# Three early weight matrices, each loaded by one DMA of whole rows instead of column pieces

## The edit

Own_q, value 0 and key 0 are each loaded by one DMA with one semaphore. What waits for a piece now waits for the matrix: `raw_landed` gives the one semaphore for every chunk. For own_q the piece was a chunk (2 KB of each row), for value 0 two chunks (4 KB), for key 0 the columns of two heads in every chunk (four runs of 1 KB in each row). Order and place of the loads stay.

```diff
-LOADS = {("own_kv", 0): 1, ("own_q", 0): 4, ("value", 0): 2, ("key", 0): 2}
+LOADS = {("own_kv", 0): 1, ("own_q", 0): 1, ("value", 0): 1, ("key", 0): 1}
 EARLY = [NUMBER[m] for m in LOADS]
...
                     kind, g = MATRICES[m]
-                    if MATRICES[m] == ("key", 0):
-                        by_head = lambda t: t.rearrange("p (c n) -> p c n", c=DC)
-                        for n, landed in enumerate(s_early[m]):
-                            sp.dma_start(by_head(raw[:, slot(m), :])[:, :, COLS[n]], by_head(d[kind][g])[:, :, COLS[n]]).then_inc(landed, 16)
-                    elif m in EARLY:
-                        w = width(m) // len(s_early[m])
-                        for n, landed in enumerate(s_early[m]):
-                            sp.dma_start(raw[:, slot(m), n * w:(n + 1) * w], d[kind][g][:, n * w:(n + 1) * w]).then_inc(landed, 16)
+                    if m in EARLY:
+                        sp.dma_start(raw[:, slot(m), 0:width(m)], d[kind][g]).then_inc(s_early[m][0], 16)
                     else:
                         sp.dma_start(raw[:, slot(m), 0:width(m)], d[kind][g]).then_inc(s_raw[slot(m)], 16)
```

## The computation

```python
def _L0_attn_ref(x, w_qkv, w_o):                 # 32 heads of 16, 8 key/value heads
    qkv = x @ w_qkv                              # own_q: 512 x 512; own_kv: 512 x 256
    ...
    probs = jax.nn.softmax(scores, axis=-1)
    out = jnp.einsum('bhst,bhtd->bhsd', probs, values)
    return out.transpose(0, 2, 1, 3).reshape(bs, seq, N_HEADS * HEAD_DIM) @ w_o

def _L0_xattn_ref(hidden_states, key_value_states, attention_mask, position_bias, ln_weight, w_q, w_k, w_v, w_out):
    x = _rmsnorm(hidden_states, ln_weight)       # 32 heads of 128
    h_q = (x @ w_q.T).reshape(b, lq, H, DH)
    h_k = (key_value_states @ w_k.T).reshape(b, lk, H, DH)
    h_v = (key_value_states @ w_v.T).reshape(b, lk, H, DH)
    score = jnp.einsum('bqhd,bkhd->bhqk', h_q, h_k) + position_bias[None]
    ...
    return hidden_states + attn @ w_out.T

x = x + _L0_attn_ref(_layernorm(x), w_qkv, w_o)
x = x + _L0_xattn_ref(_layernorm(x), ctx, mask, position_bias, ln_weight, w_q, w_k, w_v, w_out)
x = x + jnp.einsum('bsi,oi->bso', _layernorm(x), jnp.sum(alphas * bases, axis=0))
```

## The kernel as it stood

| | |
|---|---|
| measured time, median of 3 runs | 163.61 us (163.46 to 163.66) |
| span of the profiled execution, slowest core | 161.2 us (cores: 158.6 to 161.2) |
| TensorE busy | 154.7 us (96%) |
| VectorE, ScalarE busy | 119.9 us (74%), 82.3 us (51%) |
| loaded and stored by DMA | 40.60 MB, mean 252 GB/s |
| chain that ended last | TensorE 79%, DMA 10%, issue of DMAs 4%, VectorE 4% |
| granted TensorE clock | 1.000 on the slowest core |

### One profiled run, no edit

How to read it: one execution, slowest core, us unless ns; L and a number is a source line. 1 busy time by engine, 2 the same in 40 slices (tenths; PEclk the granted TensorE clock), 3 DMA queues, 4 the chain that set the end, 5 groups by cost and what they waited for, 6 DMA issues and landing times.

```text
span 161.2 us, 2926 instructions; the slowest of 8 cores (158.6 to 161.2 us)
## 1 busy us (share of the span) xinstructions
PE 154.7 (96%) x1131; PEld 135.8 (84%) x1131; DVE 119.9 (74%) x196; ACT 82.3 (51%) x209; POOL 4.5 (3%) x14
## 2 busy tenths in 40 slices
PE   7999799999999999999999999999999999999993
PEld 7853487988677798999898998898999999997892
DVE  1345144888897997976879979977979796788972
ACT  3104208868995902439283079291057564769210
POOL 2300000000000012000000000000000000000010
PEclk9999999999999999999999999999999999999999
DMA  5999999999999999999999999999978910000001
GB/s 158 108 372 263 327 333 331 327 305 348 320 312 323 355 331 311 274 316 343 352 328 349 318 281 366 342 344 307 340 258 258 348 59 0 0 0 0 0 4 65
DMA packets 10957, 40.60 MB, mean 252 GB/s; under 512 B 1344, under 2 KB 4672, under 8 KB 6976
## 3 DMA queue, kind: packets, MB, share of 16 engines
q1 hardware_dynamic: 10944, 40.42, 77.2%
HBM read 40.15 MB, written 0.26 MB: 251 GB/s over the span
## 4 chain that ended last, share of the span: by engine, by line
PE 79%; DMA 10%; SPq 4%; DVE 4%; issue 1%; DVEq 0%
PE psum L800 32%; DMA raw<-in_key 10%; PE psum L778 9%; PE psum L779 8%; PE psum L780 8%; PE psum L763 5%; PE psum L949 5%; PE psum L987 4%; SPq L269 2%; PE psum L842 1%; SPq L265 1%; PE psum L860 1%; DVE probsT L519 1%; SPq L288 1%; DVE probs L511 1%
## 5 line engine op out<-in xcount | busy, mean ns | idle before, releaser
L490 DVE TENSOR_TENSOR split_lo<-raw,split_hi 128x1024 fp32r<-128x1024 f32 x32 | 37.9, 1216 | 1.8 <-ACT split_hi L340 1.7
L340 ACT ACTIVATE split_hi<-raw 128x1024 fp32r<-128x1024 f32 x32 | 32.3, 1047 | 0.0
L800 PE MATMUL psum<-ctx,raw 128*128 128x128 f32 x256 | 31.0, 276 | 1.2 <-DMA raw<-in_key 1.2
L800 PEld LDWEIGHTS psum<-ctx,raw 128*128 128x128 f32 x256 | 29.7, 192 | 2.0 <-DMA raw<-in_key 1.0
L800 PE MATMUL psum<-xT,raw 128*128 128x128 f32 x256 | 29.9, 275 | 0.0
L800 PEld LDWEIGHTS psum<-xT,raw 128*128 128x128 f32 x256 | 29.4, 192 | 0.2
L372 ACT ACTIVATE xprobs<-xprobs,xnmax 128x128 f32<-128x128 f32 x32 | 12.5, 391 | 30.0 <-DVE xnmax L539 30.0
L349 ACT ACTIVATE probs<-probs,nmax 128x128 f32<-128x128 f32 x32 | 12.4, 389 | 7.6 <-DVE nmax L513 7.5
L511 DVE TENSOR_TENSOR probs<-psum,causal 128x512 f32<-128x512 f32 x8 | 5.5, 687 | 9.7 <-PE psum L842 9.7
L778 PE MATMUL psum<-split_hi,head_hi 128*128 128x512 f32 x28 | 12.3, 438 | 0.0
L778 PE MATMUL psum<-split_hi,cT_hi 128*128 128x512 f32 x28 | 12.1, 431 | 0.0
(11 more groups left out here) (132 smaller groups left out, 231.2 us busy)
## 6 DMA issues: line engine op xcount, KB each, us to landing
raw<-in_query SPq DMA_DIRECT2D x8, 1024.0 KB, 11.0
raw<-in_out SPq DMA_DIRECT2D x8, 1024.0 KB, 10.0
raw<-in_key SPq DMA_DIRECT2D x7, 1024.0 KB, 13.1
raw<-in_value SPq DMA_DIRECT2D x7, 1024.0 KB, 12.9
pos<-in_pos SPq DMA_DIRECT2D x8, 256.0 KB, 11.2
raw<-in_own_q SPq DMA_DIRECT2D x4, 256.0 KB, 8.0
raw<-in_value SPq DMA_DIRECT2D x2, 512.0 KB, 9.4
raw<-in_key SPq DMA_DIRECT2D x2, 512.0 KB, 13.1
```

The source lines that it names most:

```text
L340: nc.scalar.activation(half_of(split_hi, PLACE[m] % SPLIT, half), half_of(raw, slot(m), half), ACT.Copy).then_inc(s_hi, 1)
L490: nc.vector.tensor_tensor(half_of(split_lo, PLACE[m] % SPLIT, half), half_of(raw, slot(m), half), half_of(split_hi, PLACE[m] % SPLIT, half ...
L800: ins = nc.tensor.matmul(dst[:, h * P:(h + 1) * P], weights, rows[:, c, :], start=c == 0, stop=c == DC - 1)
```

## Expected

The prediction took the start as bound in turn by TensorE and arriving weights, then mostly TensorE from key 1 on. Key 1 starting 0.4 us earlier gave 163.61 - 0.4 = 163.2 us, range 162.0 to 164.5.

## Timing with the edit

Change in run time: +12.6%.

The kernel after takes 184.18 us (median of 6, 183.78 to 184.40), against 163.64 us for the kernel before on the same chip: 1.126 times as long (95% interval 1.119 to 1.134). Forecast were 163.2 us, with a range of 162.0 to 164.5.

The account below looks back on a forecast made before the run.

Parts of the forecast that it names:

- own_q 0.8 us later: Start of own_q: loaded whole it lands near 10.7 us instead of starting at 9.91, moving everything behind it by 0.8 us.
- its worst case: Value 0 lands whole no sooner than 16.36 us, so key 1 starts at 25.4 and the kernel takes 164.4 us.
- nothing would change behind key 1: After key 1's matmuls start, at 24.62 us before the change, the prediction expected no further change.
- the gain at key 0: Without 1 KB packets key 0's 1 MB takes 3.4 us, not 4.8; key 0 and key 1 land 1 to 2 us sooner.
- The issue of own_q: With fewer DMAs the queue's issue time for own_q shrinks from 1.84 us to about 0.46.
- Value 0 was forecast to land whole at 15.2 us: Likeliest case: value 0 gains 1.2 us from fewer issues and packets ahead, so key 1 starts at 24.25 us.
- The forecast gain of 0.4 us: Key 1 starts at 24.25 us instead of 24.62, taking the kernel from 163.61 to 163.2 us.
- The waits that it was to save: TensorE's waits before key 1: own_q 0.34, value 0's second half 0.49, key 0 0.78, key 1 0.38; 2.0 us, the gain's ceiling.
- 4.37 us for value 0 and the turn of the queries: Dense work between value 0's start and key 0, counted as 3.77 + 0.6 us, before key 0's 4.68.

## Afterwards

### Why the prediction was wrong

**The main cause of the loss is TensorE's clock, and what lowers it is the idle gap that the whole loads open in front of a dense run of matmuls.** The clock falls on pairs of cores (0 and 1, 2 and 3, and so on), and one lowered pair sets the time of the slowest core. With own_q in one piece TensorE stood idle 1.48 us on the slowest core and then ran own_q's matmuls at once; 4.4 us later its granted clock fell from 1.00 to 0.81 and was still there at 80 us. The same 1131 matmuls took 176.9 us instead of 154.7 and the kernel 184.18 us instead of 163.64. On one chip, the loads of before with a gap of 1.5 to 2.1 us put in before own_q (TensorE waits for all four pieces of it, and does three more warming matmuls, which only keep it busy) took 184.66 us, with 13 of 24 pairs lowered. The loads of the change with the gap filled by twelve more warming matmuls took 163.10 us, with 0 of 40, a ratio of 1.002 (0.999 to 1.004) to the executions of the kernel before without a lowered pair. The kernel before had 9 of 52 pairs lowered there.

**The step that failed.** The prediction priced a wait of TensorE by its own length: own_q 0.8 us later, in its worst case key 1 at 25.4 us and 164.4 us in all. It had no term for the clock, which was 1.00 in the profile before, and said that nothing would change behind key 1, the fourth of the large matrices after own_kv. In fact a wait of 1 to 2 us before own_q cost about 20 us: from 15.8 us on the matmuls ran at 0.81 of the clock, and most of that lies behind key 1, where the prediction had stopped counting. No value of the terms that it did have brings the sum near 184 us.

**That fewer, larger loads arrive sooner was right, but not for the reason given.** The prediction put the gain at key 0, whose 1 KB packets it priced at 212 and 221 GB/s, read from 13 to 17 us on core 5. The seven other cores got 341 to 376 GB/s in that stretch with such packets under way, so this rate is not that of the packets. The gain came earlier: from 6 to 9 us the cores got 107 to 243 GB/s before and 281 to 321 after. With own_q alone loaded whole they got 268 to 326, with value 0 and key 0 alone whole 99 to 240. Why own_q's four pieces moved slowly stays open; their rows of 2 KB alone don't explain it, as 1 KB packets moved faster later. The issue of own_q fell from 1.84 to 0.43 us (forecast about 0.46). Value 0 was forecast to land whole at 15.2 us; the one core that still waited for it, core 7, started on it at 15.10 us, and no other core of the kernel after waited for it. On the slowest core TensorE did not wait for key 0 or key 1 either.

**The late start of own_q was right in kind and too small.** Own_q was forecast to land near 10.7 us; TensorE started it at 11.48 us on the slowest core and at 10.28 to 11.54 on the others.

**The sum of the schedule alone was about right, and small.** Where the clock stayed full, the cores of the kernel after spanned 160.1 us (median of 20) and in a later session 159.6 (median of 11), the cores of before there 159.9 (median of 85). The forecast gain of 0.4 us is inside that spread. Without the clock the change is worth nothing that can be seen. The waits that it was to save, 2.0 us in all, were those of core 5, the slowest by 0.9 us: no other core of that execution waited for key 0, and only core 6 waited for key 1, 0.27 us. The sum also took 4.37 us for value 0 and the turn of the queries, where a core that had value 0 whole before it started took 3.87 us.

**What separates a pair that falls from one that doesn't is known only in part.** In the profiled execution of the kernel after, cores 0 to 5 waited 1.3 to 1.8 us for own_q, and their three pairs fell. Core 6 waited 1.55 us but its partner 7 only 0.70, and that pair did not. With whole loads for value 0 and key 0 alone, TensorE had its gap before value 0 (1.15 to 1.54 us) and the clock fell near 20 us, 4.0 to 4.9 us after value 0's start, on three of four pairs. In the kernel before the waits of one core were at most 1.04 us for own_q and 1.02 for value 0, the longest waits of two partners in one place were 1.02 and 0.69, and all four pairs of that execution stayed full. But the length of the wait draws no sharp line: with own_q alone whole, a pair that had waited 0.56 and 1.24 us fell, and one that had waited 0.70 and 0.97 did not. On the chip with the two deciding runs, moreover, the kernel before had a lowered pair in 6 of 13 executions: it stood close to the edge already. A lowered clock after a gap is therefore a matter of chance for each pair, and the change raised the chance: 23 of 40 pairs over two sessions of runs, where the kernel before had 10 of 80 over two sessions.

The Trainium skill, page "TensorE: Matmul & The Clock Gate", part "Seeing it yourself", describes a limiter of peak current that takes the whole die to 13/16 of the clock, 1.95 GHz, once three of its cores run dense matmuls, and holds it while the load lasts. The level agrees with the 0.81 measured here, and so does the holding, in all sessions but one. The rest does not agree: it was pairs of cores that fell, with cores 6 and 7 at full clock beside 4 and 5 at 0.84 on the same die, and with the gap closed all eight cores ran dense for 160 us at 0.998 of the clock or more, in each of ten executions on one chip. The measurement decides: dense work on all cores did not suffice there, and the gap before it counted.

**Still open.** That the cause lies in a jump of current on the two cores of a pair fits the pairs and the gap, but is argued and not shown. Two of four executions with the gap only partly filled (seven more warming matmuls) fell too (185.93 and 185.39 us), each with one pair at a mean clock of 0.82 and another at 0.92 or 0.97; no trace of them is at hand. And on one chip the clock came and went even in the kernel before (171.55 us, mean clocks of 0.92 to 0.98 on most cores). There closing the gap did not help: the change with the gap closed took 174.66 us, and three of four pairs fell to 0.81 some 7 to 8 us after own_q's start, with no gap before it or since. So a gap is not the only thing that lowers this clock, and nothing done here explains that chip.

### What to carry to other kernels

When a change makes TensorE of all cores wait 1 to 2 us before a dense run, look at the granted clock of every core and in every execution before the timeline, and fill the gap with cheap matmuls that last until the data is there: here that cost about 1 us of a core's span (160.9 against 159.9) and saved 20. Count the lowered pairs over several executions, since one profile at full clock does not show how near the edge a kernel stands. Read a transfer rate on all cores before you put it down to the form of the packets: here the slowest core had 216 GB/s where its seven neighbours had 341 or more.

### What the runs showed of the hardware that I had not expected

- A third clock level, 0.81, between full speed and half. In the traces with a gap it comes 4 to 5 us after the start of the run that follows it (4.4 us on the slowest core of the kernel after, 4.9 us on a core with the gap at value 0), on both cores of a pair within 0.3 us of each other (each by its own time), and the mean of a lowered core's whole span is mostly 0.83 to 0.84.
- A somewhat longer gap can bring the lower of the usual two levels, 1.2 GHz, first. With the loads of before and only the gap put in, core 2 idled 2.01 us before own_q, its clock averaged 0.57 from 12 to 16 us and own_q took 5.39 us instead of 3.70; from 16 us on it was back at 1.00 and stayed there, and the core spanned 162.7 us:

```profile
12.00:16.00 4.00, 3.95 (x6) 1.71 (x7) 0.00 (x0) 0.63 (x1) 0.00 (x0) 0.57 1.00 340
16.00:20.00 4.00, 4.00 (x14) 2.04 (x13) 2.42 (x5) 1.26 (x2) 0.00 (x0) 1.00 1.08 329
```

- In that execution three pairs had a core whose clock fell to half within 0.8 us of own_q's start (after gaps of 1.84 to 2.10 us), and none of the three fell to 0.81; the one pair that kept the full clock there on both cores did fall, and took 182.7 us. Half clock for 3 to 4 us cost 2 us, and 0.81 to the end cost 20. That the first keeps the second away is not shown: one core with a gap of 2.06 us stayed at full clock throughout beside a partner at half clock.
- Chips differ. The kernel before took 162.5 to 163.6 us on three occasions and 171.55 us on a fourth, on which the clock fell and came back in the middle of dense work.
